# Attention with transposed projections run between the heads, and V's two halves in one product

**Profile.** One profiled execution on the slowest core, in us unless ns is written; L12 is line 12 of the kernel. 1 busy time (PEld: TensorE's weight loads), 2 busy tenths in 40 slices (PEclk: granted clock), 3 DMA queues, 4 the chain that ended last, 5 costly groups with the idle time before them and its releaser, 6 DMA issues. The chain is left out here.

```text
span 1877.5 us, 44355 instructions
## 1 busy us (share of the span) xinstructions
PE 1483.6 (79%) x13322; PEld 1199.2 (64%) x13323; DVE 1299.5 (69%) x2350; ACT 710.2 (38%) x1849; POOL 732.4 (39%) x825
## 2 busy tenths in 40 slices
PE   3698697795983799997256689888988964999993
PEld 2475474673772699996123367777777752899982
DVE  5696796795877455553876599798898956555554
ACT  2385484582763233332245612222221222333330
POOL 0552552543530333331005366566564621333320
PEclk9798798897985899998578889999999975999997
DMA  3031131230226711111300000000000016511114
GB/s 98 26 104 51 47 103 28 67 103 8 91 76 203 269 45 48 50 47 42 116 0 12 12 1 1 1 1 0 0 0 0 0 68 214 207 50 45 47 40 149
DMA packets 80062, 116.06 MB, mean 62 GB/s; under 512 B 28866, under 2 KB 62915, under 8 KB 77699
## 3 DMA queue, kind: packets, MB, share of 16 engines
q1 hardware_dynamic: 69058, 89.09, 14.6%
q0 software_dynamic: 8832, 24.13, 4.3%
q10 hardware_dynamic: 2112, 2.10, 0.3%
HBM read 79.64 MB, written 35.13 MB: 61 GB/s over the span
## 5 line engine op out<-in xcount | busy, mean ns | idle before, releaser
L1928 DVE TENSOR_TENSOR_SCAN ssm_L<-ssm_bank,ssmh_identf 128x512 f32<-128x512 f32 x256 | 300.6, 1208 | 19.1 <-PE ssm_bank L1762 18.2
L1822 PEld LDWEIGHTS ssm_Y<-ssm_GL,ssmh_windows 128*128 128x128 f32 x2048 | 263.3, 194 | 58.5 <-issue 49.4
L1822 PE MATMUL ssm_Y<-ssm_GL,ssmh_windows 128*128 128x128 f32 x2048 | 283.5, 282 | 20.9 <-POOL ssm_GL L2045 10.6
L1043 ACT ACTIVATE ffn_h<-ffn_bank,ffn_b 128x256 f32<-128x256 f32 x368 | 154.6, 471 | 322.9 <-PE ffn_bank L114 322.9
L2045 POOL TENSOR_TENSOR ssm_GL<-ssm_L,ssml_G 128x512 f32<-128x512 f32 x160 | 217.4, 1363 | 134.8 <-DVE ssm_L L1928 123.2
L1199 DVE CAST ffn_hh<-ffn_h 128x512 f16<-128x512 f32 x184 | 78.6, 427 | 227.6 <-ACT ffn_h L1043 227.4
L874 POOL DMA_INDIRECT ffn_xs<-xn_rows,ffn_from_rows x92 | 91.6, 996 | 325.5 <-PE ffn_bank L951 221.1
L112 PE MATMUL ffn_bank<-ffn_hh,ffn_W 128*128 128x256 f16 x736 | 200.6, 273 | 3.4 <-DVE ffn_hl L1201 3.4
L113 PE MATMUL ffn_bank<-ffn_hl,ffn_W 128*128 128x256 f16 x736 | 200.6, 273 | 0.0
L114 PE MATMUL ffn_bank<-ffn_hh,ffn_W 128*128 128x256 f16 x736 | 200.6, 273 | 0.0
L1890 ACT ACTIVATE ssmh_windows<-ssml_dtx 128x32 f32 (+1 forms) x256 | 58.0, 228 | 345.7 <-PE ssm_Y L1822 336.2
(11 more groups left out here) (341 smaller groups left out, 3874.5 us busy)
## 6 DMA issues: line engine op xcount, KB each, us to landing
ffn_W<-split_w SPq DMA_DIRECT2D x16, 2048.0 KB, 13.4
att_piece<-in_ffn_w SPq DMA_DIRECT2D x64, 256.0 KB, 2.8
split_w<-att_piece_h SPq DMA_DIRECT2D x64, 128.0 KB, 1.7
split_w<-att_piece_l SPq DMA_DIRECT2D x64, 128.0 KB, 1.7
ffn_back<-y_rows SPq DMA_DIRECT2D x16, 512.0 KB, 5.1
xn_rows<-ffn_XN SPq DMA_DIRECT2D x8, 512.0 KB, 3.1
main_X<-in_x SPq DMA_DIRECT2D x1, 2048.0 KB, 8.3
ffn_b3b<-in_L_ffn_b SPq DMA_DIRECT2D x2, 1024.0 KB, 7.1
```

The lines of the kernel that those rows point to most:

```text
L1043: ins_ = act.activation(h[layer][:, m, :], bank[1 + 2 * layer + u][:, (m % 2) * ST:(m % 2 + 1) * ST], ACT.Gelu, bias=bias[:, ds(e + m, 1)])
L1822: ins = pe.matmul(Y[:, ds(q * S + i * P, P)], windows[:, j % WINDOWS, i, AT - j * SP_:AT - j * SP_ + P], GL[:, j % RING, i, :], start=j == ...
L1928: dve.tensor_tensor_scan(flat(L[:, j % RING, :, :]), bank[j % 2][:, :], flat(identf4[:, :, :]), 0.0, ALU.mult, ALU.add).then_inc(s["scan_d ...
```

**Timings so far.**

- median of three runs: 1881.08 us
- profiled execution, its span: 1879.26 us, 1877.5 us
- TensorE matmul busy over the span: 1483.6 us (79%)
- VectorE, ScalarE, GpSimd busy: 1299.5, 710.2, 732.4 us
- mean granted TensorE clock: 0.893 of full speed
- attention: first copy of an output transpose, last (8 in all): 163.2 us, 557.1 us

**Computes.**

```python
q = (x @ Wq).reshape(Bd, Sd, H, DH + D_ROPE)          # 16 heads, 16 + 64
q_nope, q_rope = (q[..., :DH], q[..., DH:])
c_kv = x @ Wdkv
kv = (c_kv @ Wukv).reshape(Bd, Sd, H, 2 * DH)
k_nope, v = (kv[..., :DH], kv[..., DH:])
k_rope = x @ Wkr                                       # one for all heads
q_rope, k_rope = rotated(q_rope), rotated(k_rope)      # x * cos + rotate_half(x) * sin
scores = einsum('bqhd,bkhd->bhqk', q_nope, k_nope) + einsum('bqhd,bkd->bhqk', q_rope, k_rope)
attn = softmax(where(causal, scores * scale, -1e9), axis=-1)
out = einsum('bhqk,bkhd->bqhd', attn, v).reshape(Bd, Sd, H * DH) @ Wo
```

**Modification.** Queries and keys are projected already transposed, with features on the partitions and 512 tokens in the row. The host hands over the rotated columns of the weights a second time with their halves swapped, so the rotation is two products, a multiplication of each by a table while its bank is drained, and a sum on GpSimd. A pair of heads is a job, and so is each other projection of a batch; one job is put into each head of the running batch (`job_at`), its two halves in banks 0 and 1. DMAs on SyncE's queue put the halves of queries and keys one below the other, so that a score needs two matmuls and the mask in place of three and the mask; the parts without rotation go through DRAM. V's high and low halves lie side by side with a column of ones and one of zeros, so the high probabilities are multiplied once by both, and the row sums come out of the same product. The loops over heads and batches become unrolled code; weight pieces are twice as long, half as many, and split by GpSimd alone.

```diff
-PIECES = 8
+PIECES = 4
...
+        START = [("qn", 0), ("lat", 0), ("kn", 0), ("kr", 0), ("pair", 0), ("pair", 1), ("v", 0)]
+        def job_at(g):
+            b, h = divmod(g, NH)
+            if h % 2 == 0:
+                pr = g // 2 + 2
+                return ("pair", pr) if pr < NPR else None
+            name = {1: "oT", 3: "op", 5: "lat", 7: "qn", 9: "kn", 11: "kr", 13: "v"}.get(h)
+            n = b - 1 if h < 5 else b + 1
+            return (name, n) if name and 0 <= n < B else None
...
+            def assemble(pr):
+                p = pr % (NH // 2)
+                if pr >= NH // 2:
+                    sp.wait_ge(score_ready, 3 * (2 * pr + 2 - NH))
+                sp.wait_ge(rope_high, turn["pair", pr] + 1)
+                for x in range(2):
+                    rows = slice(x * DR, (x + 1) * DR)
+                    sp.dma_start(Q[0:DR, 2 * p + x, :, :], pair[rows, pr % 2, 0, :].unsqueeze(1).broadcast_to([DR, 2, S])
+                                 ).then_inc(moved[pr % 2], 16)
+                sp.wait_ge(rope_low, turn["pair", pr] + 1)
+                for x in range(2):
+                    rows = slice(x * DR, (x + 1) * DR)
+                    sp.dma_start(Q[DR:2 * DR, 2 * p + x, 0, :], pair[rows, pr % 2, 1, :]).then_inc(moved[pr % 2], 16)
...
+            def first_half(job):
+                wait_inputs(job)
+                if nth[job]:
+                    pe.wait_ge(first_drained, nth[job])
+                if what == "pair":
+                    ins = project(bank[0][:, :], wrh, wrl, n % (NH // 2) * P, P, n // (NH // 2))
...
+            def scores(g, u):
+                if u == 0 and g % 2 == 0:
+                    pe.wait_ge(moved[g // 2 % 2], moved_by(g // 2))
...
+                    pe.matmul(out, Q[:, h, 0, q], KA[:, b % 2, 0:n], start=True, stop=False)
+                    pe.matmul(out, Q[0:QK, h, 1, q], KB[0:QK, h, 0:n], start=False, stop=False)
+                    ins = pe.matmul(out[:, n - P:n], identb[:, :], upper_neg[:, :], start=False, stop=True)
...
-                        ins = product3(pe, bank[7][:, i * DH:(i + 1) * DH],
-                                       (pth[:, par, at:at + P], ptl[:, par, at:at + P]),
...
+                        pe.matmul(bank[7][:, out_at:out_at + 2 * (DH + 1)], pth[:, g % 2, at:at + P],
+                                  v[:, b % 2, j, h, :, :].rearrange("p x d -> p (x d)"), start=j == 0, stop=False)
+                        ins = pe.matmul(bank[7][:, out_at:out_at + DH + 1], ptl[:, g % 2, at:at + P], v[:, b % 2, j, h, 0, :],
+                                        start=False, stop=j == i)
...
+            for g in range(NG):
+                job, more = job_at(g), g + 1 < NG
+                transpose_probs(g, 0)
+                transpose_probs(g, 1)
+                if more:
+                    scores(g + 1, 0)
+                first_half(job)
+                if g >= 1:
+                    weigh_values(g - 1)
+                if more:
+                    scores(g + 1, 1)
+                transpose_probs(g, 2)
+                if more:
+                    scores(g + 1, 2)
+                second_half(job)
...
+            def invert_sums(g):
+                dve.wait_ge(out_ready, g + 1)
+                dve.reciprocal(rinv[:, :].unsqueeze(2), outputs(g)[:, :, 0, DH:DH + 1]).then_inc(inverted, 1)
+                dve.tensor_copy(both[:, :, :], outputs(g)[:, :, 1, 0:DH]).then_inc(inverted, 1)
+                dve.wait_ge(inverted, 3 * g + 2)
+                dve.tensor_tensor(both[:, :, :], outputs(g)[:, :, 0, 0:DH], both[:, :, :], ALU.add).then_inc(inverted, 1)
...
+            for g in range(NG):
+                job, last, more = job_at(g), job_at(g - 1) if g else None, g + 1 < NG
+                low_probs(g, 0)
+                if more:
+                    maxima(g + 1, 0)
+                if last:
+                    drain(last, 1)
+                low_probs(g, 1)
+                if g >= 1:
+                    invert_sums(g - 1)
+                if more:
+                    maxima(g + 1, 1)
+                if g >= 1:
+                    normalise(g - 1)
+                if job:
+                    drain(job, 0)
+                low_probs(g, 2)
+                if more:
+                    maxima(g + 1, 2)
...
+                if g % 2 == 0:
+                    high_piece(g // 2)
+                    low_piece(g // 2)
...
-        wq, wd, wk = pair("wq", [P, KD, NH * HD]), pair("wd", [P, KD, LAT]), pair("wk", [P, KD, DR])
+        wr, wt, wx = pair("wr", [P, KD, NH * DR]), pair("wt", [P, KD, NH * DR]), pair("wx", [P, KD, NH * DH + LAT + 4 * DR])
```

More of the change, by code:

```diff
@@ L308, in attention_stage @@
[L308 to L315, removed]
@@ new lines, in attention_stage, with wait_drained @@
+        done = START + [job_at(g) for g in range(NG) if job_at(g)] + [("oT", B - 1), ("op", B - 1)]
+        nth = {job: n for n, job in enumerate(done)}
+        nth_second = {job: n for n, job in enumerate(j for j in done if j[0] != "lat")}
+        turn = {job: n for n, job in enumerate(j for j in done if j[0] in ("pair", "kr"))}
+        def wait_drained(eng, job):
+            eng.wait_ge(first_drained, nth[job] + 1)
+            if job in nth_second:
+                eng.wait_ge(second_drained, nth_second[job] + 1)
@@ L335, in passed_on @@
[L335 to L349, removed]
@@ L368, in over_heads, with load @@
[L368 to L376, removed]
+            def load(n):
+                e, q = divmod(n, PIECES)
+                sp.dma_start(piece[:, n % 2, :], ffn_w[e, q, :, :]).then_inc(piece_in[n % 2], 16)
@@ new lines, in store, with put_nope @@
+            def store(n):
+                e, q = divmod(n, PIECES)
+                sp.wait_ge(piece_low, n + 1)
+                sp.dma_start(split_w[e, :, :].rearrange("p (x n) -> p x n", x=2)[:, :, q * PIECE:(q + 1) * PIECE],
+                             halves[:, n % 2, :, :]).then_inc(piece_out[n % 2], 16)
+            def put_nope(job):
+                what, b = job
+                wait_drained(sp, job)
+                if b:
+                    sp.wait_ge(nope_in[1], HALF_IN * b)
+                for x, part in enumerate((qnh, qnl) if what == "qn" else (knh, knl)):
+                    sp.dma_start(nope[what == "kn", x, :, :].rearrange("(t p) n -> p t n", p=P), part[:, :, :]).then_inc(nope_out[what], 16)
@@ new lines, in get_nope @@
+            def get_nope(job, half):
+                what, b = job
+                heads = slice(half * NH // 2, (half + 1) * NH // 2)
+                if b:
+                    sp.wait_ge(score_ready, 3 * (b * NH - NH // 2 * (1 - half)))
+                sp.wait_ge(nope_out[what], 32 * (b + 1))
+                for r, x in enumerate((0, 0, 1) if what == "qn" else (0, 1, 0)):
+                    rows = slice(DR + r * DH, DR + (r + 1) * DH)
+                    to = Q[rows, heads, 1, :] if what == "qn" else KB[rows, heads, :]
+                    sp.dma_start(to, nope[what == "kn", x, half * P:(half + 1) * P, :].rearrange("(h d) n -> d h n", d=DH)
+                                 ).then_inc(nope_in[half], 16)
@@ new lines, in _ @@
+            put_nope(("qn", 0))
+            put_nope(("kn", 0))
+            get_nope(("qn", 0), 0)
+            get_keys(0, 0)
+            get_nope(("kn", 0), 0)
+            assemble(0)
+            load(0)
+            load(1)
+            assemble(1)
+            for g in range(NG):
+                b, h = divmod(g, NH)
+                if g % 2 == 0 and g >= 2 and g // 2 + 1 < NPR:
+                    assemble(g // 2 + 1)
+                if h == 1:
+                    get_nope(("qn", b), 1)
+                if h == 3:
+                    get_nope(("kn", b), 1)
+                    get_keys(b, 1)
+                if b + 1 < B:
+                    if h == 9:
+                        put_nope(("qn", b + 1))
+                    if h == 11:
+                        put_nope(("kn", b + 1))
+                        get_nope(("qn", b + 1), 0)
+                    if h == 13:
+                        get_keys(b + 1, 0)
+                        get_nope(("kn", b + 1), 0)
+                if g % 2:
+                    n = g // 2
+                    store(n)
+                    if n + 2 < NE * PIECES:
+                        load(n + 2)
@@ L378, in _, with project @@
+            for i in range(2):
+                sp.wait_ge(piece_out[i], 16 * (NE * PIECES // 2))
+            sp.wait_ge(rows_cleared, 16)
         @block.tensor
         def _(pe):
-            pe.sem_inc(qkT_ready, 4)
-            def project(b):
+            def project(out, wh, wl, at, width, b):
+                tok = slice(b * S, (b + 1) * S)
                 for k in range(KD):
-                    tok = ds(b * S, S)
-                    ins = product3(pe, bank[0][0:LAT, :], (wdh[:, k, :], wdl[:, k, :]), (XTh[:, k, tok], XTl[:, k, tok]),
```

(298 more changed lines are left out.)

392 lines of the change are left out of this document (99 added, 293 removed).

**Effect.** New time over old: 0.9365, so faster.

The kernel takes 1760.5 us (median of four, 1759.38 to 1765.29) against 1881.23 us: a ratio of 0.9365, 95% interval 0.9346 to 0.9383. The profiled execution took 1765.29 us, the slowest of the four; its span is 1763.3 us against 1877.5 us, 114.2 us less.

What follows compares the result with a forecast made beforehand. VectorE and TensorE were both nearly full, at 5.4 and 5.0 us a head; 6.0 us was taken. Removing 200 us between heads, adding 61 in heads and 40 outside gave -99, about 1782; predicted 1785 us, range 1748 to 1832.

Steps and rivals of the forecast that it cites:

- -200 + 61 + 40: Attention stage, us: 200 between batches removed, 61 added by longer heads, 40 left outside the heads; sum -99, about 1782.
- The 40 us outside the heads: Attention stage: 25 us before the first head, 10 us after the last, 5 us for splitting almost twice the weights.
- I take 6.0 us: Length of an attention head after the change, above VectorE's 5.4 us; 64 x 0.95 = 61 us more in the heads.
- 5.4 us a head against TensorE's 5.0: Predicted work per attention head after the change: VectorE 5.4 us, TensorE 5.0 us.
- should stay hidden: Attention heads: GpSimd's weight pieces and rotation sums, near 3 us per head, were expected to add no time.
- The feared side: Attention heads: late query/key copies or drains holding TensorE make heads 8 us, +29 us, 1910 us; slower given 0.07.

**Why the prediction was right, and which step was off.**

The forecast was 1785 us, with 1748 to 1832 us as its range; 1760.5 us was measured. The direction, the mechanism (the work between the batches put into the heads, at the price of longer heads) and most of the sum held; the length of a head and the engine that sets it did not.

**The main cause.** Before the change, attention ran 16 heads of about 5.05 us and then, for some 50 us per batch, projected, rotated, split and added with no head running: 200 us in four batches. The change puts these jobs into the heads of the batch before. With the jobs alone moved back out from between the heads, and all else of the rewriting kept, the kernel took 1855.13 us, 94.6 us more than the 1760.5 us of the change. That is most of the gain of 120.7 us over the 1881.23 us of the kernel before.

**The lighter heads** (two products for a score in place of three, no transposes and copies of queries and keys, V's two halves in one product) are the smaller part taken by themselves. In that same run heads took 4.21 us in place of 5.05 us, 54 us over 64 heads, yet the whole was only 1.35% (0.98 to 1.72) faster than before: the jobs done in a row leave 54 to 59 us without a head between batches, where it was 49 to 50 us before. That GpSimd's sums and the copies through DRAM, one after another, make them longer is likely and not shown. By this the two parts work together: the jobs fill room that the lighter heads leave. How much the jobs between the old, heavier heads would win was not tried, so how the gain divides between the two stays open.

**V's halves in one product**, which gave the change its name, are not where the time went. With V in three products again, and VectorE's copy and addition gone, the kernel took 1767.48 us; the ratio's interval, 0.9369 to 0.9401, overlaps the change's, 0.9346 to 0.9383. Twelve heads in a row at a granted clock of 1.00 show what the times do not: 5.74 us a head in that kernel, 5.58 us in the change. Over 64 heads that is an estimated gain of 11 us from V's halves in one product, of a total of 120.7 us; the times themselves differ by 7 us.

**The sum.** In the profiled executions the heads cost 64 x (5.73 - 5.05) = 44 us more, and 30 us ahead of the first head, 9 us behind the last and 3 us of weight splitting stay outside: -200 + 44 + 42 = -114 us, and the span fell by 114.2 us. The prediction had -200 + 61 + 40. That the measured sum meets the span to a few tenths is luck: its terms are rounded by some us, and 3 us by which the later stages took longer are not among them. The 40 us outside the heads had been put down without a row (25, 10 and 5 us against the 30, 9 and 3 measured), so that they came out is luck in part.

**The step that failed** is "I take 6.0 us" for a head: 5.73 us were measured, and this is 17 us of the sum. It rested on VectorE as the fuller engine, 5.4 us a head against TensorE's 5.0. The runs put TensorE a little ahead. With two of VectorE's operations left out of every head (0.19 and 0.22 us) the kernel took 1762.06 us, no less; with 0.88 us less TensorE work per head it took 1743.28 us, 17 us less, and heads of 5.43 us. Two kernels that differ only in ten of TensorE's matmuls a head, about 0.25 us, have heads of 5.54 and 5.74 us at a granted clock of 1.00. In the trace of the change VectorE is busy 40.6 to 45.2 of 50 us in running heads, 4.84 us per head of 5.73 over all of them; TensorE is busy 43.7 to 48.4, 5.10 us per head. In the timeline TensorE runs without a gap through a pair's projection while ScalarE waits 1.07 us for the next head's transposes and VectorE another 0.59 us. VectorE was oversized for two reasons. Its sum started from the whole head of 5.05 us, though VectorE was busy only 47.42 of 50 us in the kernel before, 4.79 us per head: this is 0.26 us of the excess. And durations were added where operations overlap: a drain that lasts 0.68 us lets the next operation start after 0.60 us.

**A smaller step that was off** is that GpSimd's sums "should stay hidden". Twelve times in the change ScalarE waited 1.07 to 1.71 us for a sum of a rotation, and TensorE then 1.49 to 1.87 us for the exponentials behind it, 18.9 us in all. No run took these waits away, so what they cost the kernel is not known.

**The feared side**, queries and keys assembled too late by one queue and heads of 8 us, did not come: over all 64 heads TensorE waited three times for them, 3.9 us, though the DMA engines moved 150 to 175 GB/s in that time, against 102 GB/s before.

**What to carry to other kernels.**

Where a pipeline stops between batches, price the stop before the work in it. Here 50 us without a head, four times, were the larger part: lighter heads alone, with the stops kept, made the kernel 1.35% faster, and with the stops filled it was 6.35%. Filler cut into halves of about 1.3 us fitted into a pipeline whose two fullest engines were already about 95% busy, and the same rewriting had made the heads lighter. When two engines are this close, an operation spared on one of them may show nothing; take work from each alone and see which moves the time, and compare heads at the same granted clock. When an engine's work is summed from rows, start from its busy time and not from the length of the stretch, and add distances between starts, not durations.

**What was not expected of the hardware.**

An operation of VectorE with two operands in SBUF (the on-chip memory beside TensorE's banks) was held until GpSimd's addition, subtraction or copy with operands in SBUF had ended. The kernel before normalised a head's output from a bank in 211 to 225 ns; the change keeps the sum of the halves in SBUF, and there the same 128x64 multiplication takes up to 1103 ns (64 of them, shortest, median, longest):

```profile
L717 DVE TENSOR_TENSOR att_O<-att_both,att_rinv x64: 214/320/1103, 81.5 to 437.8; 128x64 f32<-128x64 f32 x64
```

Of these, 45 took longer than 230 ns. Every one of the 45 started while GpSimd was in an addition or a subtraction with two operands in SBUF, and ended about 0.08 us after it. A copy with one operand in SBUF held it too: in the run with the jobs outside the heads, beside GpSimd's copy from 113.38 to 114.42 us, a multiplication from 114.07 us took 0.43 us.

One case from the run with the jobs outside the heads, GpSimd's timeline and then VectorE's:

```profile
104.34 2.13 POOL L803 TENSOR_TENSOR att_halves<-att_piece,att_halves 128x1024 f16<-128x1024 f32 x1 [0.18 <-POOL att_halves L799]
```
```profile
104.58 0.22 DVE L690 TENSOR_TENSOR att_both<-att_bank,att_both 128x64 f32<-128x64 f32 x1
104.72 0.55 DVE L671 TENSOR_REDUCE att_nmax<-att_bank 128x1 f32<-128x384 f32 x1
105.18 1.37 DVE L695 TENSOR_TENSOR att_O<-att_both,att_rinv 128x64 f32<-128x64 f32 x1
```

The multiplication starts at 105.18 us and ends at 106.55 us, just after GpSimd's subtraction ends at 106.47 us; the addition and the maximum ahead of it, which read a bank, run beside GpSimd unhindered. The Trainium skill, "SBUF — State Buffer", section "Who interferes with whom", says that a VectorE instruction with two SBUF inputs contends with a GpSimd instruction that reads SBUF, and one with at most one SBUF input does not; these three rows agree with it. It cost no time that the runs show: the kernel that reads the bank again for this operation, and leaves out the copy and the addition ahead of it, took 1762.06 us against 1760.5 us.

A matmul of 34 columns costs TensorE's stream no more than one of 17. Their starts alternate at a distance of 0.02 to 0.03 us (timeline of the change, PE alone with its weight loads, PEld, left out by "..."):

```profile
213.57 0.18 PE L573 MATMUL att_bank<-att_v,att_pth 128*128 128x34 f16 x1
...
213.60 0.17 PE L575 MATMUL att_bank<-att_v,att_ptl 128*128 128x17 f16 x1
...
213.62 0.18 PE L573 MATMUL att_bank<-att_v,att_pth 128*128 128x34 f16 x1
```

The Trainium skill, "TensorE: Matmul & The Clock Gate", section "Back-to-back issue gap", gives a floor of about 25 ns between matmuls of up to 64 columns; these rows agree with it.
